# Routing a mixture of experts while the layer before it is still running: raw rows at the gate, identities earlier, counts later

### What is the reference?

```python
xn = layernorm(x)
agg = segment_sum(xn[src], dst)
g = relu((xn + agg) @ W1 + b1) @ W2 + b2
q, k, v = xn @ Wq.T + bq, xn @ Wk.T + bk, xn @ Wv.T + bv      # 8 heads of 64
q = softmax(q, over the 64) / 8;  k = softmax(k, over the rows)
x2 = x + g + q @ (k.T @ v)                                     # per head
xf = layernorm(x2)
scores = softmax(xf @ Wg + bg);  e = argmax(scores)
out = x2 + scores[e] * (relu(xf @ W1[e] + b1[e]) @ W2[e] + b2[e])
```

### Which lines change?

The gate no longer reads normalised rows. ScalarE scales each raw row by min(rstd of the first layernorm, 1), and these rows are turned and split; Wg has its column means over the 512 inputs subtracted (`wgc`), which takes the place of subtracting the row mean, and the logits are multiplied by rstd / scale afterwards (`row_factor`). `turn_2` of tile t-1 and `gate` of tile t-2 stand inside `rows_2` of tile t. Tiles 0 to 4 are routed (`route(0)`) and ranked (`rank(0)`) while tiles 6 to 8 run, tiles 5 to 9 afterwards. The probabilities are brought into slot order by a product and no longer stored with the rows. The identities are added before the context and not in the query stage, and the tiles of the last layer wait each for its own query tile and not for all ten. The second count group of a value tile comes one tile later. The core of the diff:

```diff
+            def scaled(t):                                   # ScalarE
+                act.wait_ge(l_free, t + 1)
+                act.wait_ge(tr_done, T_F + t)
+                act.activation(qf[:, 2, :], X[:, t, 0:D], ACT.Copy, scale=row_scale[:, t:t + 1]).then_inc(scaled_ok, 1)
+            for t in range(T):
+                if t >= 1:
+                    high_2(t - 1)
+                scaled(t)
+                if t < K4:
+                    a_relu(2 * K4 + t)
+                if i < W_ALL:
+                    w_part(i)
+                    i += 1
+                if t == GR[0][1]:
+                    root_2(0)
...
             def rows_2(t):                                   # TensorE
...
-                    pe.wait_ge(tr_free, T_F)
+                pe.wait_ge(tr_free, T_Q + t + 1)
...
-                layer(range(K4 - 1))
+                layer([0])
+                if t == 8:
+                    rank(0)
+                layer([1, 2])
+                if t >= 1:
+                    turn_2(t - 1)
+                if t >= 2:
+                    gate(t - 2)
...
+            gate(T - 2)
             turn_2(T - 1)
-            gate(T - 2)
             gate(T - 1)
+            rank(1)
...
             for t in range(T):                               # TensorE, value tiles (ScalarE alike)
                 v_rows(t)
                 count_group(q)
                 q += 1
-                if t < T - 1:
+                if t >= 1:
                     count_group(q)
                     q += 1
...
+            dve.wait_ge(cnt_free, 2 + WGROUPS)               # VectorE
+            identities(0)
             dve.wait_ge(c_done, 1)
...
             for t in range(2, T):
                 q_first(t)
-                if t == 2:
-                    identities(range(T))
...
+            for t in range(T):
+                if t >= 1:
+                    low_2(t - 1)
+                rows_2(t)                                    # residual, bn_stats, bn_aggr
                 if t < K4:
                     a_low(2 * K4 + t)
                 if i < W_ALL:
                     w_part(i)
                     i += 1
+                if t == 5:
+                    inverse_2(0)
+                if t == 6:
+                    route(0)
+                if t == 7:
+                    dve.wait_ge(rank_done, 1)
+                    picked(GR[0][1], ps[:, AB, 0:GR[0][1] * NE].rearrange("p (t e) -> p t e", e=NE))
+                    tiles_of(GR[0][1])
+                    slots(*GR[0])
+            low_2(T - 1)
+            inverse_2(1)
+            route(1)
```

More of the change, by code:

```diff
@@ L45 @@
 ET = (N + NE * (P - 1)) // P
-ROW = D + 3
+ROW = D + 2
 AHEAD = 6
 EMPTY = NPAD - 1
+ROUND = float(3 * 2 ** 22)
+GR = ((0, 5), (5, T))
 WS = 64.0
@@ L64 @@
 H_IOTA, H_TRI, H_ONE, H_THR = 0, P, 2 * P, 3 * P
-H_ALL = 4 * P
+H_TILE, H_HALF, H_MINUS = 4 * P, 4 * P + 32, 4 * P + 32 + NE
+H_ALL = H_MINUS + 2 + T
+H_TOK = H_MINUS + 2
+HALF = (P - 1) / 2
 R_BQ, R_BV, R_B2, R_BG = 0, D, 2 * D, 3 * D
@@ L88, in constants @@
     h[:, H_ONE:H_ONE + P] = 1
+    h[:, H_TILE:H_TILE + ET] = np.arange(ET) * P
+    h[:, H_HALF:H_HALF + NE] = HALF / P
+    h[:, H_MINUS:H_TOK] = -HALF / P
+    h[:, H_TOK:H_ALL] = np.arange(T)[None, :] * P + p[:, None] - EMPTY
     return f, h
@@ L162, in build @@
         qs = [qf[:, s, :] for s in range(QR)]
+        xg = [halves(qf[:, s, :], 0, D, "p (k n) -> p k n", k=K4) for s in range(2)]
         rf = bc[:, R_BV:R_BV + 2 * D].rearrange("p (s n) -> p s n", s=2)
@@ L213, in build @@
         oh, rk = sm2(T, NE), sm2(T, NE)
[L214 to L221, removed]
+        ohh = sm(T * NE // 2).bitcast(F16).rearrange("p (t e) -> p t e", t=T)
+        lmax, lsum, lpick, slot, hi_f = sm(T), sm(T), sm(T), sm(T), sm(T)
+        tile_h = sm(T // 2).bitcast(F16)
+        low_h = sm(T).bitcast(F16).rearrange("p (t j) -> p t j", j=2)
+        prob, prob_h, prob_l = sm(T), sm(T // 2).bitcast(F16), sm(T // 2).bitcast(F16)
+        prob_s = sm(ET)
+        token_h = csh[:, H_TOK:H_TOK + T]
+        wgc = sm2(K4, NE)
+        row_scale, row_back, row_factor = sm(T), sm(T), sm(T)
+        stage_w = stage.rearrange("p a b -> p (a b)")
+        slot_low = stage_w[:, 0:T * P // 2].bitcast(F16).rearrange("p (t n) -> p t n", t=T)
+        slot_tile, slot_token, slot_ph, slot_pl = (
+            stage_w[:, T * P // 2 + i * T * ET // 2:T * P // 2 + (i + 1) * T * ET // 2].bitcast(F16).rearrange("p (t n) -> p t n", t=T)
+            for i in range(4))
         token_i = sm(ET, I32)
-        ne_i, tiles, base, ends = sm(NE, I32), sm(NE), sm(NE), sm(NE)
+        tiles, base, ends = sm(NE), sm(NE), sm(NE)
         tri_p = rk.rearrange("p a b -> p (a b)")[:, 0:NE * NE].rearrange("p (a b) -> p a b", a=NE)
-        tile_p = lgle[:, 0:ET * NE].rearrange("p (j e) -> p j e", j=ET)
+        tile_p = stage_w[:, 1024:1024 + ET * NE].rearrange("p (j e) -> p j e", j=ET)
         texp_f, texp = sm(ET), sm(ET, I32)
@@ L502, in _ @@
             pe.matmul(ps[0:1, AB, 0:1], foundh[:, 0:1], onesh[:, 0:1], start=True, stop=True).then_inc(ed_total, 1)
+            pe.wait_ge(wg_lo, 1)
+            for k in range(K4):
+                for s in range(2):
+                    mm = pe.matmul(ps[:, AB + 1, 0:NE], onesh, wgs[:, k, s, :], start=(k == 0 and s == 0), stop=(k == K4 - 1 and s == 1))
+            mm.then_inc(wg_sum, 1)
             pe.wait_ge(key_ok, 2)
@@ L585, in _ @@
[L585 to L598, removed]
+            rk_o = ps[:, AB, 0:T * NE]
@@ new lines, in _, with rank, add @@
+            ne_o = ps[:, PB + 3, 0:NE]
+            def rank(g):
+                a, b = GR[g]
+                pe.wait_ge(hot_ok, g + 1)
+                def add(o, lhs, rhs, start=False):
+                    return pe.matmul(o, lhs, rhs, start=start, stop=(g == 1), skip_group_check=True)
+                if g == 0:
+                    add(rk_o, onesh, csh[:, H_MINUS:H_MINUS + 1].to_broadcast([P, T * NE]), start=True)
+                add(rk_o[:, a * NE:b * NE], csh[:, H_TRI:H_TRI + P], ohh[:, a:b, :].rearrange("p t e -> p (t e)"))
+                for back in range(1, b - a):
+                    add(rk_o[:, (a + back) * NE:b * NE], onesh, ohh[:, a:b - back, :].rearrange("p t e -> p (t e)"))
+                if g == 0:
+                    for t in range(a, b):
+                        add(rk_o[:, b * NE:T * NE].rearrange("p (t e) -> p t e", e=NE), onesh,
+                            ohh[:, t:t + 1, :].to_broadcast([P, T - b, NE]))
+                    add(ne_o, onesh, csh[:, H_HALF:H_HALF + NE], start=True)
+                for t in range(a, b):
+                    mm = add(ne_o, onesh, ohh[:, t, :])
+                mm.then_inc(rank_done, 1)
@@ L599, in _ @@
+            pe.wait_ge(wgc_ok, 3)
+            for t in range(T):
+                rows_2(t)
+                if t < K4:
+                    agg(2 * K4 + t)
+            gate(T - 2)
             turn_2(T - 1)
-            gate(T - 2)
             gate(T - 1)
[L603 to L607, removed]
@@ L608, in _ @@
-            for t in range(T):
[L609 to L614, removed]
+            rank(1)
+            pe.wait_ge(tile_ok, 1)
+            pe.wait_ge(low_ok, 2)
+            for t in range(T):
+                mm = pe.matmul(ps[:, PB, 0:ET], slot_low[:, t, :], slot_token[:, t, :], start=(t == 0), stop=(t == T - 1))
@@ L1074, in _ @@
             q = KB
+            one_hots(q)
+            q += 1
             for t in range(T):
-                one_hots(q)
-                q += 1
                 v_low(t)
+                if q < WGROUPS:
+                    one_hots(q)
+                    q += 1
                 if 1 <= t < 4:
                     turned_e(K4 - 1, t - 1)
-                if t < T - 2:
+                if 1 <= t and q < WGROUPS:
                     one_hots(q)
@@ L1119, in _ @@
             dve.tensor_scalar(flag[0:1, :], ps[0:1, AB, 0:1], float(EDGES), None, ALU.is_lt).then_inc(flag_ok, 1)
+            dve.tensor_scalar(row_scale, rstd, 1.0, None, ALU.min).then_inc(scale_ok, 1)
+            dve.wait_ge(wg_sum, 1)
+            dve.scalar_tensor_tensor(wgc, ps[:, AB + 1, 0:NE].unsqueeze(1).to_broadcast([P, K4, NE]), -1 / (WS * D), wgf,
+                                     ALU.mult, ALU.add).then_inc(wgc_ok, 1)
+            dve.wait_ge(wgc_ok, 1)
+            dve.tensor_scalar(wgs[:, :, 0, :], wgc, WS, None, ALU.mult).then_inc(wgc_ok, 1)
+            dve.wait_ge(wgc_ok, 2)
+            dve.scalar_tensor_tensor(wgs[:, :, 1, :], wgc, WS, wgs[:, :, 0, :], ALU.mult, ALU.subtract).then_inc(wgc_ok, 1)
             w_part(W_E0)
@@ L1122, in _, with identities @@
             w_part(W_E0 + 1)
+            def identities(base):
+                for a in range(T):
+                    dve.tensor_tensor(at[:, a, a * P:(a + 1) * P], at[:, a, a * P:(a + 1) * P], ident, ALU.add).then_inc(at_ok, 1)
+                dve.wait_ge(at_ok, base + T)
+            dve.wait_ge(cnt_free, 2 + WGROUPS)
+            identities(0)
```

(193 more changed lines are left out.)

117 lines of the change are left out of this document (38 added, 79 removed).

### What does the profiler show before the change?

How to read it: one execution, slowest core, us unless ns; L and a number is a source line. 1 busy time by engine, 2 the same in 40 slices (tenths; PEclk the granted TensorE clock), 3 DMA queues, 4 the chain that set the end, 5 groups by cost and what they waited for, 6 DMA issues and landing times.

```text
span 344.0 us, 6063 instructions
## 1 busy us (share of the span) xinstructions
PE 292.9 (85%) x2225; PEld 179.3 (52%) x2225; DVE 245.2 (71%) x497; ACT 157.8 (46%) x329; POOL 37.7 (11%) x42
## 2 busy tenths in 40 slices
PE   0589998999789999699999799995984389999990
PEld 0444545666445567355555455562553237778760
DVE  3999476698687857887887704668666716888882
ACT  2322466677534343756768713232114036665630
POOL 0010000000000000000000000000000053676532
PEclk9999999999999999989999989998995579999997
DMA  7751032111000003042323502139220043344410
GB/s 264 262 157 32 0 122 63 62 31 59 36 0 3 0 2 124 0 124 62 121 65 79 164 3 61 65 139 349 85 81 19 3 123 95 107 156 145 148 60 0
DMA packets 17308, 29.83 MB, mean 87 GB/s; under 512 B 3627, under 2 KB 8107, under 8 KB 17152
## 3 DMA queue, kind: packets, MB, share of 16 engines
q1 hardware_dynamic: 13232, 20.93, 18.4%
q0 software_dynamic: 2800, 7.31, 6.9%
q10 hardware_dynamic: 1248, 1.21, 1.2%
HBM read 24.24 MB, written 7.09 MB: 91 GB/s over the span
## 4 chain that ended last, share of the span: by engine, by line
PE 63%; DVE 21%; ACT 7%; DMA 4%; issue 3%; POOL 1%; ACTq 0%; DVEq 0%; POOLq 0%
PE ps L360 14%; PE ps L362 13%; PE ps L361 13%; PE ps L494 13%; PE ps L413 3%; DVE zone L951 2%; DVE small L910 2%; DVE zone L1023 2%; PE ps L622 2%; DVE two L936 2%; ACT zone L677 2%; DVE one L1215 2%; DVE small L1051 2%; PE ps L573 1%; DMA X<-x 1%
## 5 line engine op out<-in xcount | busy, mean ns | idle before, releaser
L360 PE MATMUL ps<-zone 128*128 128x512 f16 (+2 forms) x168 | 62.5, 372 | 0.3 <-DVE two L946 0.3
L362 PE MATMUL ps<-zone 128*128 128x512 f16 (+2 forms) x168 | 62.3, 371 | 0.0
L361 PE MATMUL ps<-zone 128*128 128x512 f16 (+2 forms) x168 | 62.3, 371 | 0.0
L494 PE MATMUL ps<-one,two 128*128 128x420 f16 (+1 forms) x240 | 45.9, 348 | 3.1 <-DVE one L1170 3.1
L337 POOL DMA_INDIRECT two<-token_rows,small x17 | 17.8, 1048 | 257.7 <-DVE small L1317 248.2
L494 PEld LDWEIGHTS ps<-one,two 128*128 128x128 f16 x240 | 23.9, 100 | 23.9 <-DVE one L1170 3.6
L951 DVE SCALAR_TENSOR_TENSOR zone<-stage,zone 128x1024 f16<-128x1024 f32 x26 | 31.7, 1219 | 6.0 <-ACT zone L677 5.9
L1023 DVE TENSOR_TENSOR zone<-csh,zone 128x1024 f16<-128x1024 f16 (+1 forms) x60 | 35.6, 646 | 0.0
L771 ACT ACTIVATE qf<-qf,small 128x64 f32<-128x64 f32 x80 | 20.2, 334 | 20.1 <-DVE small L1095 20.1
L677 ACT ACTIVATE zone<-stage 128x1024 f16<-128x1024 f32 x26 | 27.3, 1051 | 1.2 <-DMA stage<-w 1.2
L362 PEld LDWEIGHTS ps<-zone 128*128 128x128 f16 x168 | 16.5, 98 | 18.4 <-issue 0.8
(11 more groups left out here) (178 smaller groups left out, 585.9 us busy)
## 6 DMA issues: line engine op xcount, KB each, us to landing
stage<-w SPq DMA_DIRECT2D x16, 512.0 KB, 3.9
token_rows<-X SPq DMA_DIRECT2D x5, 512.0 KB, 5.3
stage<-g SPq DMA_DIRECT2D x4, 512.0 KB, 4.8
one<-b2f SPq DMA_DIRECT2D x1, 2048.0 KB, 9.4
X<-x SPq DMA_DIRECT2D x1, 1024.0 KB
stage<-wk SPq DMA_DIRECT2D x2, 512.0 KB, 5.4
stage<-wv SPq DMA_DIRECT2D x2, 512.0 KB, 3.7
stage<-wq SPq DMA_DIRECT2D x2, 512.0 KB, 3.6
```

The lines of the kernel that those rows point to most:

```text
L360: pe.matmul(o, lhs[0], rhs[0], start=start, stop=False)
L361: pe.matmul(o, lhs[0], rhs[1], start=False, stop=False)
L362: return pe.matmul(o, lhs[1], rhs[0], start=False, stop=stop)
L494: mm = pe.matmul(o, zz[:, a, s, m * P:(m + 1) * P], at[:, a, n0:n0 + n], start=(a == 0 and s == 0), stop=(a == T - 1 and s == 1))
```

### What were the times without the change?

| what | us |
| --- | --- |
| median of three runs | 346.53 (346.04 to 347.43) |
| profiled execution, its own time | 345.9 |
| its span | 344.0 |
| TensorE busy in the span | 292.9 (85%) |
| VectorE busy | 245.2 (71%) |
| ScalarE busy | 157.8 (46%) |
| TensorE busy from 140 to 150 us, and from 190 to 200 us | 6.87 and 7.70 |
| TensorE busy from 230 to 240, 250 to 260 and 260 to 270 us | 5.74, 7.00 and 4.06 |
| the ten identity additions (L1170), VectorE | 2.10 |
| VectorE idle before the context's first step (L1128) | 0.61 |

### Faster or slower?

The kernel now needs 5.2% less time.

The changed kernel takes 328.04 us (median of four runs, 327.33 to 328.36) where the kernel before took 346.28 us beside it: a ratio of 0.948 (95% interval 0.944 to 0.952), 18.2 us less. The profiled span went from 344.0 to 326.5 us.

| stretch | before, us | after, us | less by |
| --- | --- | --- | --- |
| start to the first query tile's first step | 126.76 | 122.71 | 4.05 |
| to the first residual of the last layer | 75.24 | 70.87 | 4.37 |
| to its last residual | 53.46 | 50.50 | 2.96 |
| to the routing of the last tiles (gates done) | 9.64 | 4.59 | 5.05 |
| to the first gather | 9.57 | 7.23 | 2.34 |

A forecast was written before the change was run, and what follows sets the result against it. TensorE was taken to set the pace through the products, the change acting where it waits. Terms of 2.6 + 2.3 + 0.8 + 3.0 + 4.6 + 1.5 - 0.5 = 14.3 us gave 332.2 us; 333.5 us was predicted, between 328 and 340.

The forecast's parts named there:

- The tail: From tile 9's residual to the first routing step: only tile 9 left, 5.0 us in place of 9.56, 4.6 us less.
- Routing to gather: From routing to the first gather, 9.57 us before: fewer steps, ten rank products for twenty, half the comparison done; 1.5 us saved.
- The last layer's loop: Turns within the last layer: scaled raw rows need no statistics and stand ahead of ScalarE's weight load; 3.0 us counted.
- waits for normalised rows: Turns in the last layer wait 5.7 us for these rows, 4.3 us of it once, behind ScalarE's weight load.
- The identities: Ten additions moved ahead of the context end the first aggregate's 3.1 us wait; context about 1.5 us later; 2.6 us counted.
- the query wait: Last layer's first tile waits 2.3 us for the last turned query; asking only for query tile 0 saves 2.3 us.
- the weight sums: A cost of the change, counted as 0.5 us added.
- The counts: Count groups moved by one value tile should save 0.8 us of small waits there.
- the small waits there: TensorE's waits at the counts, of which moving them one value tile should save 0.8 us.
- The sum: All terms together: 2.6 + 2.3 + 0.8 + 3.0 + 4.6 + 1.5 - 0.5 = 14.3 us less, or 332.2 us.
- new waits on VectorE: Some of the 14.3 us gain should turn into these, so 333.5 us was predicted rather than 332.2 us.
- The way to a slower kernel: VectorE, in strict order, holds up residual rows by 2 us in each of ten tiles: 349 us; chance of slower 0.04.

### Why was the prediction right, and which of its terms were not?

**The main cause.** Most of the 18.2 us comes from the last layer and the routing behind it: raw rows, scaled by a known factor, go through turn and gate inside the next tile's product. With only the parts ahead of the gates (counts, identities, single query tiles) put into the old kernel it took 339.06 us; the rebuilt last layer, gate and routing then bring it to 328.04 us, 11.0 us of the gain. The old kernel beside that run took 343.97 us; by the 4.9 us gained on it 13.3 us are left for the rebuilt part. About half of it hangs on the rows being raw: when their scaling merely waited for the mean and variance, the changed kernel took 334.38 us, 6.3 us more. With the last four tiles' turns and gates put after the products it took 330.40 us, and with the first five tiles routed at the end 330.03 us.

**The tail was right in mechanism and near in size.** The prediction counted 4.6 us less from the last residual to the routing, since only one tile is left to scale, turn and split. The old trace shows 9.64 us and the new one 4.59 us. The old kernel had four tiles to turn and six to gate there, in pairs, and the last pair first needed its statistics and five small steps. Of the steps counted for tile 9 some took longer (residual and scaling 0.7 us each, counted 0.6) and others less (four transposes 0.67 us in place of 1.0, a small step 0.2 in place of 0.25).

**Routing to gather was put too low**, at 1.5 us less; it fell from 9.57 to 7.23 us, 2.3 us. The steps on half the tiles are shorter as well as fewer: the one-hot comparison took 0.83 us for ten tiles and takes 0.49 us for five, and a routing step on five tiles 0.20 us in place of 0.24.

**The last layer's loop was right in its main wait and in its sum**: 3.0 us counted, 2.96 us measured between first and last residual. The 4.26 us for which the old kernel's TensorE stood before one pair of turns, while ScalarE waited 1.16 us for weights and converted them ahead of its copies, is gone (old kernel, TensorE and ScalarE):

```profile
237.27 1.59 PE L573 MATMUL ps<-cst,qf 128*128 128x128 f32 x8 [4.26 <-DVE qf L1210]
```

```profile
232.90 1.06 ACT L677 ACTIVATE zone<-stage 128x1024 f16<-128x1024 f32 x1 [1.16 <-DMA stage<-w]
```

That the sum met the number so closely is partly luck. The 5.7 us of waits for normalised rows that it started from were not all in the loop, as 1.06 us of them stood in the tail; and the old kernel's granted clock was 0.57 in the 4 us after the long wait, where the changed kernel runs the whole loop at 1.00, which the sum left out. Two waits of 1.0 and 1.3 us for scaled tiles are new: the first because VectorE finishes a weight half and six small steps before that tile's residual, the second in the tail, where nothing covers it. The first of them:

```profile
233.63 0.66 PE L602 MATMUL ps<-cst,qf 128*128 128x128 f32 x4 [1.01 <-ACT qf L890]
```

**The identities were put too high and the query wait too low; that their sum came out is luck.** The prediction added 2.6 us for the identities ahead of the context and 2.3 us for the shorter wait at the last layer, less 0.5 us for the weight sums, 4.4 us. The stretch from the first query tile's first step to the first residual did shorten by 4.37 us, from 75.24 to 70.87 us. But with the identities alone put back into the query stage it was 71.6 us: they are worth 0.7 us there, and the kernel took only 0.8 us more (328.83 us), although TensorE's wait of 3.1 us for them was back. The other 3.6 us came with the wait for single query tiles (weight sums included). Of these, 1.5 us lie behind the wait: the old kernel's TensorE waited 2.30 us and then ran slowly, at a granted clock of 0.53 over the next 3.5 us, so that the first residual came 5.0 us after the first product; with the identities put back it came after 3.5 us, at 1.00.

```profile
196.99 0.58 PE L360 MATMUL ps<-zone,two 128*128 128x512 f16 x1 [2.30 <-DVE one L1109]
```

What failed for the identities is the step that took their wait for plain loss of TensorE's time: the query stage now runs at the pace of ScalarE's exponentials and VectorE's steps around them. The changed kernel's chain there (start us, us, what):

```profile
163.09 2.03 ACT qf L812 x8
165.14 0.70 DVE small L1152
166.10 0.69 DVE qf L1156
166.79 0.60 DVE one L1160
167.39 0.50 DVE two L1166
167.90 0.61 DVE qf L1143
168.53 0.70 DVE small L1146
169.25 2.03 ACT qf L812 x8
```

One tile takes 6.16 us (163.09 to 169.25), all of it on ScalarE and VectorE. TensorE, freed of the wait for the identities, waits in new places (2.6 us for ScalarE's copies, and 1.3 us for weights where it waits 0.4 us with the identities put back). Whether the identities would be worth more with the old query wait was not tried.

**The counts are the term that was mis-sized most.** The prediction gave them 0.8 us, from "the small waits there". With the old order of the counts put back the kernel took 331.89 us, 3.85 us more, of which 3.4 us lie ahead of the first residual. The trace of the kernel before held the number: in the value stage TensorE waited 2.34 us at once for a count group, then 0.57, 0.57 and 0.48 us. With that group behind the second value tile, TensorE runs that tile's products while VectorE still makes the one-hots, and a single wait of 1.07 us is left. The longest wait before, then the one that is left:

```profile
89.46 0.56 PE L413 MATMUL ps<-zone 128*128 128x110 f16 x8 [2.34 <-DVE zone L1023]
```

```profile
90.59 0.56 PE L430 MATMUL ps<-zone 128*128 128x110 f16 x8 [1.07 <-DVE zone L1071]
```

**A loss that was not forecast:** from the first gather to the end it takes 1.3 us longer, 0.85 us of it in the products of the first expert tile, where the granted clock fell to half for a while (7.00 us against 6.15 us).

**The sum** of 14.3 us was rounded down to 13 us for new waits on VectorE. These came, but the counts alone brought 2.6 us more than allowed, and 328.04 us lies only just inside the range of 328 to 340 us, 5.5 us under the 333.5 us that were forecast. The way to a slower kernel, VectorE holding back every residual by 2 us, did not happen: TensorE was idle for 1.0 us in one tile of the loop. Its price of 349 us does not follow from its own terms either: ten times 2 us on top of 332.2 us is 352 us.

### What carries over to other kernels?

Where a per-row factor commutes with a product, feed the product with what needs no reduction and apply the factor to its small result; then the work between two layers fits inside the next tile's product, and only the last tile's chain stays in the tail. A wait's length is not its worth: one of 3.1 us in the middle of a stage was worth 0.7 us, since the other engines set the pace behind it, and one of 2.3 us ahead of the last layer was worth 3.6 us with what its removal brought behind it, 1.5 us of that since the products there ran slowly. So before counting a wait, look which engine sets the pace once it is gone, and how slowly TensorE runs behind it. And read a stage's waits one by one: a group's total hides the single long one, here 2.34 us.

### What did the runs show of the hardware?

A wait of TensorE can cost more than its length. In the kernel before, TensorE waited 2.30 us before the last layer's first tile and came out slow (stretch, length, TensorE busy, weight loads, VectorE, ScalarE, GpSimd, granted clock, DMA share, GB/s):

```profile
196.90:200.40 3.50, 3.42 (x9) 1.26 (x10) 0.01 (x1) 0.28 (x1) 0.00 (x0) 0.53 0.17 64
200.40:204.00 3.60, 3.60 (x30) 2.23 (x28) 0.69 (x1) 0.00 (x0) 0.00 (x0) 1.00 0.02 5
```

At the lower level of 1.2 GHz for most of that stretch, its 512-column products started 0.43 us apart (197.36, 197.79, 198.22) and at 2.4 GHz 0.22 us apart (201.15, 201.37, 201.58). Seven or eight products at 0.21 us extra are some 1.6 us, an estimate from these rows, on top of the wait; from the first product to the first residual the changed kernel needs 1.5 us less (3.5 against 5.0 us). After the changed kernel's 1.3 us wait at the same place the granted clock stayed at 1.00. The Trainium skill, "TensorE: Matmul & The Clock Gate", section "Wait — 56ns, not 53.3ns?", gives 426.7 and 215.7 ns from start to start for 512 columns at the two clocks; the trace agrees.

The clock also took back part of the gain at the first expert tile. First the kernel before, then the changed one, from the first expert product to its tile's evacuation:

```profile
282.80:288.95 6.15, 6.13 (x65) 4.88 (x66) 2.74 (x6) 3.86 (x9) 3.00 (x3) 1.00 0.46 127
```

```profile
264.30:271.30 7.00, 7.00 (x62) 5.89 (x63) 2.77 (x7) 3.90 (x9) 2.98 (x3) 0.76 0.39 112
```

Both had waited 1.4 us just before. In the changed kernel the clock was then at half from 266 to 268 us, in the middle of the products. So it was in each of the five runs made from the changed kernel (0.50 over 2 us of the first expert tile), and in the run of the old kernel with only the parts ahead of the gates it stayed at 1.00, with 6.13 us: the loss goes with the rebuilt last layer and routing. Ahead of the turn of the first gathered rows the changed kernel runs twenty products of 17 columns (the probabilities in slot order) that the kernel before does not have; whether these are the reason was not tried.

In-order queues let a delay grow. With the scaling waiting for the mean and variance, each scaled tile came some 0.95 us later after its residual, and the kernel took 6.3 us more: the weight halves behind the scaling on ScalarE, and the residuals behind those on VectorE, moved too. The Trainium skill, "PSUM — Partial Sum Buffer", section "Engine vs sequencer instructions", calls the queues of ScalarE and VectorE strict FIFO; VectorE's waits of 1.53 and 1.74 us for a weight half that stood behind the scaling agree.
